# When the last norm table is made, how the early projections share banks, and when the first key is read back

**Profiler page.** One profiled execution on the slowest core, in us unless ns is written; L12 is line 12 of the kernel. 1 busy time (PEld: TensorE's weight loads), 2 busy tenths in 40 slices (PEclk: granted clock), 3 DMA queues, 4 the chain that ended last, 5 costly groups with the idle time before them and its releaser, 6 DMA issues.

```text
span 415.2 us, 13028 instructions; the slowest of 8 cores (413.5 to 415.2 us)
## 1 busy us (share of the span) xinstructions
PE 391.7 (94%) x5480; PEld 311.7 (75%) x5480; DVE 309.6 (75%) x874; ACT 155.4 (37%) x325; POOL 187.6 (45%) x166
## 2 busy tenths in 40 slices
PE   8976879999999999999999998999999989999997
PEld 3555666776777777767777663889999989999996
DVE  3989375868977977878888996666666666666675
ACT  1863345755655665656545586600000000000000
POOL 8400027886789899859959101022211101114332
PEclk9998569999999999999999999999999999999999
DMA  7348791341242331231210001300000000000111
GB/s 192 127 126 241 187 225 54 90 127 41 90 111 59 90 103 40 66 102 41 65 40 2 2 2 24 151 4 3 4 4 2 3 4 3 2 4 3 44 54 75
DMA packets 14341, 27.04 MB, mean 65 GB/s; under 512 B 1690, under 2 KB 10090, under 8 KB 14154
## 3 DMA queue, kind: packets, MB, share of 16 engines
q1 hardware_dynamic: 14246, 26.19, 21.6%
q10 hardware_dynamic: 36, 0.02, 0.0%
HBM read 16.78 MB, written 9.31 MB: 63 GB/s over the span
## 4 chain that ended last, share of the span: by engine, by line
PE 79%; DVE 15%; issue 3%; ACT 2%; DVEq 0%; ACTq 0%
PE ps_t L1220 14%; PE ps_t L1017 11%; PE ps_m L1220 11%; PE ps_o L1220 10%; PE ps_m L1003 10%; PE ps_o L1145 9%; DVE row_max L805 5%; PE ps_o L1042 2%; PE ps_o L1049 2%; PE ps_o L1162 2%; DVE sums L518 1%; DVE parts L822 1%; DVE stats L799 1%; DVE recip L882 1%; PE ps_k L1077 1%
## 5 line engine op out<-in xcount | busy, mean ns | idle before, releaser
L805 DVE TENSOR_REDUCE row_max<-ps_m 128x1 f32<-128x512 f32 x208 | 123.1, 636 | 40.6 <-PE ps_m L1003 40.3
L706 ACT ACTIVATE probs<-ps_t 128x512 f32<-128x512 f32 x177 | 96.6, 595 | 65.9 <-PE ps_t L1017 65.6
L518 POOL TENSOR_TENSOR sums<-probs 128x1024 f32<-128x1024 f32 x23 | 54.6, 2376 | 88.2 <-ACT probs L706 88.2
L1003 PE MATMUL ps_m<-kstack,qstack 96*128 96x256 f32 x384 | 85.2, 303 | 3.4 <-DVE row_max L805 3.4
L518 POOL TENSOR_TENSOR sums<-sums,probs 128x1024 f32<-128x1024 f32 x36 | 85.5, 2376 | 6.2 <-ACT probs L706 1.4
L1017 PE MATMUL ps_t<-qstack,kstack 98*128 98x256 f32 x354 | 80.3, 310 | 4.2 <-DVE norm L794 2.5
L1017 PEld LDWEIGHTS ps_t<-qstack,kstack 98*128 98x128 f32 x354 | 55.7, 194 | 23.9 <-issue 15.5
L1003 PEld LDWEIGHTS ps_m<-kstack,qstack 96*128 96x128 f32 x384 | 63.0, 199 | 7.9 <-DVE row_max L805 5.4
L612 POOL COPY state<-before 128x104 f32<-128x104 f32 x44 | 12.1, 274 | 104.9 <-DVE before L967 104.9
L1145 PE MATMUL ps_o<-probs,v 128*32 128x256 f32 x768 | 52.2, 388 | 0.0
L1220 PE MATMUL ps_o<-before,w_pairs 128*64 128x91 f32 x960 | 47.7, 241 | 0.0
(11 more groups left out here) (144 smaller groups left out, 464.9 us busy)
## 6 DMA issues: line engine op xcount, KB each, us to landing
parts_of_k_and_q<-parts SPq DMA_DIRECT2D x29, 256.0 KB, 3.2
kstack<-parts_of_k_and_q SPq DMA_DIRECT2D x17, 256.0 KB, 3.6
qstack<-parts_of_k_and_q SPq DMA_DIRECT2D x12, 256.0 KB, 3.1
kstack<-parts_of_k_and_q SPq DMA_DIRECT2D x17, 128.0 KB, 3.5
x_all<-x_dram SPq DMA_DIRECT2D x4, 512.0 KB, 8.0
w_later<-sweep_dram SPq DMA_DIRECT2D x1, 1728.0 KB, 8.0
qstack<-parts_of_k_and_q SPq DMA_DIRECT2D x12, 128.0 KB, 2.8
out_dram<-out_cols SPq DMA_DIRECT2D x3, 416.0 KB, 2.4
```

The lines of the kernel that those rows point to most:

```text
L518: engine.tensor_tensor(sums[:, place, :], first, probs[:, tile % P_RING, :], ALU.add).then_inc(s_add[adder], 1)
L706: nc.scalar.activation(probs[:, n % P_RING, 512 * half:512 * half + 512], score_bank(2 * n + half)[0][:, :], ACT.Exp, scale=SCALE).then_in ...
L805: vec.tensor_reduce(row_max[:, p % 2, w, half:half + 1], ps_m[m % M_RING][:, 0:n * L], AX.X, ALU.max).then_inc(s_mr, 1)
L1003: last = mm(ps_m[m % M_RING][:, L * k:L * k + L], qstack[0:PARTS, p % Q_RING, h, 128 * qt:128 * qt + 128], kstack[0:PARTS, PLACE[j], h, :] ...
```

**Old kernel.**

| | before |
|---|---|
| time, median of 3 runs | 418.64 us (417.99 to 418.91) |
| the profiled execution: its time, and its span on the slowest core | 416.97 us, 415.2 us |
| PE busy | 391.7 us (94%) |
| DVE busy | 309.6 us (75%) |
| ACT busy | 155.4 us (37%) |
| POOL busy | 187.6 us (45%) |
| chain that ended last, by engine | PE 79%, DVE 15%, issue 3%, ACT 2% |
| row maxima (L805) on that chain | 5% |
| PE waits for the norm table (L794) ahead of the scores | 2.5 us |
| granted clock by slices of 10.4 us, from 31.1 us | 0.8, 0.5, 0.6, then 0.9 or more |

**Task.**

```python
x = x + attention(_gn(x), w_in, b_in, w_out, b_out)   # layer 0
x = x + four_sweeps(_gn(x), w_down, w_up, w_right, w_left)   # layer 1

# attention: 4 samples of T = 26 images, 128 channels, L = 256 positions, 4 heads
q = xt @ wq.T + bq
kv = xt[:, idx]          # for each image its 3 or 4 neighbour images
k = kv @ wk.T + bk
v = kv @ wv.T + bv
scores = einsum('bthqd,bthkd->bthqk', qh, kh) / sqrt(dh) + key_bias
out = softmax(scores) @ vh

def _gn(v, G=32, eps=1e-5):       # mean and variance of each image and group of 4 channels
    return (g - m) / sqrt(s + eps)
```

**Change tried.** The statistics of images 11 to 19 move from slots -12 to -5 to slots -4 to 1, and the four stages of the third table from slots -5, -4, -3, -1 to 1, 2, 3, 4; its square root is taken in slot 4, between exponentials. TensorE no longer waits for it at slot 0 but at slot 5. The early projections become nine jobs, each of one or two parts (K or Q of an image) in one bank, ordered by when they are needed; before, a job was one image. Four jobs (before five) stand ahead of slot -12. The evictions go with them. On the DMA queue the first key (image 0) is read back right behind its own write, ahead of the other writes.

```diff
-PREP_SLOT = [None] * BY_SLOT + [-12, -10, -5, -4, 5, 13, 21, 29, 37, 45, 53, 61, 69]
...
+JOBS = [((KEY, 0),), ((ASKED, 2),), ((KEY, 4), (KEY, 5)), ((KEY, 6), (KEY, 7)), ((ASKED, 6), (KEY, 8)),
+        ((ASKED, 4), (KEY, 9)), ((ASKED, 7), (ASKED, 8)), ((ASKED, 10),), ((ASKED, 5), (KEY, 10))]
...
+JOB_SLOT = {-12: 4, -5: 5, -4: 6, -3: 7, -2: 8}
+HI_SLOT = {-11: 4, -4: 5, -3: 6, -2: 7, -1: 8}
+LO_SLOT = {-3: 5, -2: 6, -1: 7, 0: 8}
+G_SLOT = {-12: 8, -9: 9, -8: 10}
...
-K_WRITE_SLOT = [-40, None, None, None, -38, -37, -35, -31, -29, 0, 1] + [s + 4 for s in PREP_SLOT[EARLY:]]
-Q_WRITE_SLOT = [None, None, -39, None, -25, -1, -30, 3, 2, None, 3] + [s + 4 for s in PREP_SLOT[EARLY:]]
-STACK_SLOT = [-37, None, None, None, -34, -33, -32, -28, -1, 3, 6] + [s + 9 for s in PREP_SLOT[EARLY:]]
-QUERY_SLOT = [None, -36, -27, -24] + [max(8 * p - 22, Q_WRITE_SLOT[QUERY[p]] + 5) for p in range(4, OWN)]
...
+K_WRITE_SLOT = [-40, None, None, None, -37, -36, -35, -30, -28, 0, 2] + [s + 4 for s in _late]
+Q_WRITE_SLOT = [None, None, -38, None, -24, 2, -29, 1, 1, None, 1] + [s + 4 for s in _late]
+STACK_SLOT = [-39, None, None, None, -33, -32, -31, -26, -25, 4, 6] + [s + 9 for s in _late]
+QUERY_SLOT = [None, -34, -27, -1] + [max(8 * p - 22, Q_WRITE_SLOT[QUERY[p]] + 5) for p in range(4, OWN)]
...
-LAST_STAGES = {-5: 0, -4: 1, -3: 2, -1: 3}
-LAST_ROOT_SLOT = -2
+LAST_STAGES = {1: 0, 2: 1, 3: 2, 4: 3}
+LAST_ROOT_SLOT = 4
...
-STATISTICS = {-12: range(11, 12), -11: range(12, 13), -10: range(13, 14), -9: range(14, 15), -5: range(15, N)}
+STATISTICS = {-4: range(11, 12), -3: range(12, 13), -2: range(13, 14), -1: range(14, 15), 0: range(15, 17), 1: range(17, N)}
...
-            return ps_k if which >= Y_TABLE else ps_t[0] if which == 2 else ps_m[M_RING - 1]
+            return ps_k if which >= 2 else ps_m[M_RING - 1]
...
-            def hi_parts(j):
-                act.wait_ge(s_kq, jobs_until(j))
...
+            def hi_parts(n):
+                act.wait_ge(s_kq, n + 1)
+                for at, (kind, j) in enumerate(JOBS[n]):
...
                 if s == LAST_ROOT_SLOT:
                     square_root(2, TABLES[2])
+                if s == -1:
...
+                if s == -5:
+                    lo_parts(4)
...
-            k_and_q(4)
-            k_and_q(5)
-            k_and_q(6)
+            k_and_q(3)
...
-                        pe.wait_ge(s_lo, jobs_until(EARLY - 2))
-                        pe.wait_ge(s_norm, len(TABLES))
+                        pe.wait_ge(s_lo, EARLY_JOBS - 1)
...
                 if r == MAX_AT and live(i + 1) and i + 1 > 0:
+                    if i == 0:
+                        pe.wait_ge(s_norm, len(TABLES))
                     max_rows_product(i + 1, s)
                 if LAST_STAGES.get(s, 2) < 2:
-                    pe.wait_ge(s_lo, jobs_until(8))
+                    pe.wait_ge(s_v, EARLY - 1)
+                    pe.wait_ge(s_mc, 1)
                     group_average(2, LAST_STAGES[s], TABLES[2])
```

More of the change, by code:

```diff
@@ L107 @@
 URGENT = NEEDS[0] + 1
-BY_SLOT = max(KEYS[1]) + 1
-assert 0 not in KEYS[0] and QUERY[0] == 0 and QUERY[1] in KEYS[0] and BY_SLOT == 7
+assert QUERY[0] == 0 and KEYS[0] == [1, 2, 3] and QUERY[1] == 2 and sorted(KEYS[1]) == [0, 4, 5, 6]
 STACKS = [(QUERY[0], 1)] + [(j, 0) for j in KEYS[0]]
[L113 to L121, removed]
@@ L124 @@
-PREP_SLOT = [None] * BY_SLOT + [-12, -10, -5, -4, 5, 13, 21, 29, 37, 45, 53, 61, 69]
-AT = {s: j for j, s in enumerate(PREP_SLOT) if s is not None}
-EARLY = sum(s is None or s < 0 for s in PREP_SLOT)
-LO_AT = {s + 3: j for s, j in AT.items()}
+KEY, ASKED = range(2)
+JOBS = [((KEY, 0),), ((ASKED, 2),), ((KEY, 4), (KEY, 5)), ((KEY, 6), (KEY, 7)), ((ASKED, 6), (KEY, 8)),
+        ((ASKED, 4), (KEY, 9)), ((ASKED, 7), (ASKED, 8)), ((ASKED, 10),), ((ASKED, 5), (KEY, 10))]
+EARLY = 11
+EARLY_JOBS = len(JOBS)
@@ new lines @@
+JOBS += [((KEY, j), (ASKED, j)) if j in QUERY else ((KEY, j),) for j in range(EARLY, N)]
+JOB_OF = {part: n for n, job in enumerate(JOBS) for part in job}
+K_JOB = [(KEY, j) in JOB_OF for j in range(N)]
+Q_JOB = [(ASKED, j) in JOB_OF for j in range(N)]
+assert all(K_JOB[j] != ((j, 0) in STACKS) for j in range(N))
+assert all((j in QUERY) == (Q_JOB[j] or (j, 1) in STACKS) for j in range(N))
+JOB_SLOT = {-12: 4, -5: 5, -4: 6, -3: 7, -2: 8}
+HI_SLOT = {-11: 4, -4: 5, -3: 6, -2: 7, -1: 8}
+LO_SLOT = {-3: 5, -2: 6, -1: 7, 0: 8}
@@ L128 @@
+G_SLOT = {-12: 8, -9: 9, -8: 10}
+PREP_SLOT = {j: 5 + 8 * (j - EARLY) for j in range(EARLY, N)}
+for _j, _s in PREP_SLOT.items():
+    G_SLOT[_s], JOB_SLOT[_s + 1], HI_SLOT[_s + 2], LO_SLOT[_s + 3] = _j, *[EARLY_JOBS + _j - EARLY] * 3
 VALUE_SLOT = {-12: 0, -11: 1, -10: 2, -9: 3, -8: 4, -7: 5, -6: 6, -5: 7, -3: 8, -2: 9, -1: 10}
-VALUE_SLOT.update({s + 4: j for s, j in AT.items() if j >= EARLY})
+VALUE_SLOT.update({s + 4: j for j, s in PREP_SLOT.items()})
 COPY_SLOT = {s + 1: j for s, j in VALUE_SLOT.items()}
@@ L131 @@
 assert len(VALUE_SLOT) == len(COPY_SLOT) == N
-K_WRITE_SLOT = [-40, None, None, None, -38, -37, -35, -31, -29, 0, 1] + [s + 4 for s in PREP_SLOT[EARLY:]]
-Q_WRITE_SLOT = [None, None, -39, None, -25, -1, -30, 3, 2, None, 3] + [s + 4 for s in PREP_SLOT[EARLY:]]
-STACK_SLOT = [-37, None, None, None, -34, -33, -32, -28, -1, 3, 6] + [s + 9 for s in PREP_SLOT[EARLY:]]
-QUERY_SLOT = [None, -36, -27, -24] + [max(8 * p - 22, Q_WRITE_SLOT[QUERY[p]] + 5) for p in range(4, OWN)]
-assert all(STACK_SLOT[j] <= 8 * p - AHEAD for p in range(3, OWN) for j in KEYS[p] if K_JOB[j])
+_late = [PREP_SLOT[j] for j in range(EARLY, N)]
@@ L139 @@
+K_WRITE_SLOT = [-40, None, None, None, -37, -36, -35, -30, -28, 0, 2] + [s + 4 for s in _late]
+Q_WRITE_SLOT = [None, None, -38, None, -24, 2, -29, 1, 1, None, 1] + [s + 4 for s in _late]
+STACK_SLOT = [-39, None, None, None, -33, -32, -31, -26, -25, 4, 6] + [s + 9 for s in _late]
+QUERY_SLOT = [None, -34, -27, -1] + [max(8 * p - 22, Q_WRITE_SLOT[QUERY[p]] + 5) for p in range(4, OWN)]
+assert all(STACK_SLOT[j] <= 8 * p - AHEAD for p in range(1, OWN) for j in KEYS[p] if K_JOB[j])
 assert all(QUERY_SLOT[p] <= 8 * p - AHEAD for p in range(1, OWN))
@@ L161 @@
 MAX_AT = 5
-assert all((s - MAX_AT) % 8 == 0 for s in PREP_SLOT[EARLY:])
+assert all((s - MAX_AT) % 8 == 0 for s in PREP_SLOT.values())
 ACT_ROWS = 2
@@ L168 @@
 for _j in range(N):
-    _free = [k for k, m in enumerate(_busy) if PREP_SLOT[_j] is not None and 8 * LAST_USE[m] + 10 < PREP_SLOT[_j]]
+    _free = [k for k, m in enumerate(_busy) if _j >= EARLY and 8 * LAST_USE[m] + 10 < PREP_SLOT[_j]]
     _k = _free[0] if _free else len(_busy)
@@ L430, in units_until, with kq_bank @@
             return UNIT0[p + 1]
[L432 to L439, removed]
+        def kq_bank(n):
+            first, second, a, b = ps_o[0], ps_o[1], ps_t[0], ps_t[1]
+            return (first, second, first, a, b, first, b, a, first)[n] if n < EARLY_JOBS else ps_k
         def v_bank(j):
@@ L535, in _ @@
                         if s == slots[j] and (K_JOB, Q_JOB)[first // 2][j]:
-                            sp.wait_ge(s_lo, jobs_until(j))
+                            sp.wait_ge(s_lo, JOB_OF[first // 2, j] + 1)
                             sp.dma_start(parts_dram[j, first:first + 2].rearrange("k c l -> c k l"),
@@ L657, in stacked_hi @@
                 last.then_inc(s_sh, 1)
-            def hi_parts(j):
-                act.wait_ge(s_kq, jobs_until(j))
[L661 to L667, removed]
+            def hi_parts(n):
+                act.wait_ge(s_kq, n + 1)
+                for at, (kind, j) in enumerate(JOBS[n]):
+                    if (kind, j - PARTS_RING) in JOB_OF:
+                        act.wait_ge((s_wr, s_wq)[kind][j - PARTS_RING], 16)
+                    bias = (B_K, B_Q)[kind]
+                    last = nc.scalar.activation(parts[:, j % PARTS_RING, 2 * kind, :], kq_bank(n)[:, L * at:L * at + L],
                                                 ACT.Identity, bias=cst[:, bias:bias + 1])
@@ L681, in _ @@
             stacked_hi(5)
-            hi_parts(QUERY[1])
+            hi_parts(1)
             make_g(4)
+            make_g(5)
             stacked_hi(6)
+            make_g(6)
             stacked_hi(7)
[L686 to L690, removed]
+            make_g(7)
+            hi_parts(2)
+            hi_parts(3)
             for s in range(FIRST_SLOT, LAST_SLOT):
@@ L717, in _ @@
                     act.dma_start(stacked_max(p), max_rows[:, p % 2, :].bitcast(F32)).then_inc(s_mk[p % 2], 16)
[L718 to L721, removed]
+                if s in G_SLOT:
+                    make_g(G_SLOT[s])
+                if s in HI_SLOT:
+                    hi_parts(HI_SLOT[s])
                 if s in COPY_SLOT:
@@ L817, in stacked_lo, with lo_parts @@
                 last.then_inc(s_sl, 1)
-            def lo_parts(j):
-                dve.wait_ge(s_hi, jobs_until(j))
-                for k, bias in [(0, B_K)] * K_JOB[j] + [(1, B_Q)] * Q_JOB[j]:
+            def lo_parts(n):
+                dve.wait_ge(s_hi, n + 1)
```

(50 more changed lines are left out.)

**Estimate beforehand.** VectorE was taken as the bound before slot 0, with key reads holding slot -4. Slot 0 comes 9.5 us sooner, slots 0 to 4 give back 4 us: 5.5 us gained, 413.1 us, between 409.5 and 416.6.

**Outcome.** Change in run time: +0.38%.

The changed kernel takes 419.88 us (median of 9 runs, 418.88 to 420.57) against 417.99 us of the kernel before on the same chip. The ratio of the two is 1.0038, with a 95% interval of 1.0022 to 1.0055: slower, by 1.6 us at the ratio. The forecast was 413.1 us, between 409.5 and 416.6.

The account below looks back on a forecast made before the run.

Parts of the forecast that it names:

- Ahead of slot 0: Before the first exponentials: VectorE freed, key reads hold slot -4 until near 38.5 us, slot 0 near 46.5 us, 9.5 us sooner.
- That gives back 4 us: Slots 0 to 4: 11.6 us of VectorE work against 10.1 us now, plus hand-overs and table loads, lose 4 us.
- hand-overs: Slots 0 to 4: two passes of the last norm table through TensorE add about 1.5 us.
- table loads: Inside the exponentials: the square root costs two loads of 1.28 us, of which about 1 us holds the scores.
- the sum: Slots 0 to 4: VectorE's 11.6 us, about 1.5 us of hand-overs and about 1 us of table loads.
- the way to the other side: Slots 0 to 4: idle TensorE stays at half clock through the next query, losing some 11 us, near 420 us; slower 0.07.
- The other part: Ahead of slot 0: three pair evictions of 0.86 us move behind slot -5 or shrink; key reads gain well under a microsecond.

**Why the prediction was wrong.**

The main cause of the measured outcome is the last norm table, made between the first exponentials. It is a chain that goes VectorE, TensorE, VectorE, TensorE, VectorE, ScalarE, VectorE, and scores, maxima and exponentials stand behind it in the order of each engine's program. In the changed kernel slots 0 to 4 took 17.3 us and slots 5 to 7 took 8.2 us, before 10.2 and 4.9 us. With the table back ahead of attention, and every other part of the change kept (but for one projection job in another bank and one a slot later), they took 7.9 and 4.9 us, and the kernel ran at 0.9921 (0.9892 to 0.9950) of the time of the kernel before on its chip, where the changed kernel ran at 1.0038 (1.0022 to 1.0055).

- **Ahead of slot 0 the prediction held.** It said that VectorE would be freed but that the keys of the second query, which go through DRAM, would hold slot -4 at about 38.5 us, and that slot 0 would begin near 46.5 us, 9.5 us sooner. On the core that it read, slot -4 began at 39.57 us and slot 0 at 47.35 us, 8.6 us sooner; over the eight cores the median of slot 0 came 9.4 us sooner.

- **The step that failed: "That gives back 4 us".** It was the work and the waits that slots 0 to 4 get, priced at 11.6 us of VectorE's work, 1.5 us of hand-overs and 1 us of table loads, 14.1 us in all against 10.1 us before. They took 17.3 us over the cores (18.2 us on the one read), and slots 5 to 7, for which nothing was put down, took 3.3 us more. The give-back was 10.4 us against the 9.4 us won. On the core read VectorE was busy for 14.1 of the 18.2 us and idle for 4.1 us, where the sum had 11.6 and 2.5. Against the kernel with the table ahead of attention, slot 1 (the first group average) took 5.8 us instead of 1.3, slot 2 (the second) 5.3 instead of 2.2, and slot 4 (the square root) 3.8 instead of 2.0.

- **Work was added up where from slot 2 on a chain of waits had to be followed.** The sum took VectorE as the limit of all these slots. In slots 0 and 1 it was: on the core read it was busy for 6.9 of 7.0 us, while TensorE idled 3.23 us ahead of the first average. In the rest it was busy for 7.2 of 11.2 us. With the nine statistics moved to slot -5, which took five of them, 1.8 us, out of slots 0 and 1, slot 1 took 4.8 us and not 5.8, though GpSimd's first addition then held the first operation of the table for 1.2 to 1.4 us; slots 2 to 4 took that back, and slots 0 to 4 took 17.2 us in all.

- **Left out: GpSimd holds VectorE.** A multiplication of 9 columns took 1.82 us where it took 0.17 us before, on every core, and ended 0.01 us after GpSimd's addition beside it (59.01 and 59.00 us). With GpSimd's second and third addition cut to 8 columns it took 0.17 us, slots 0 to 4 took 16.5 us, and the cores with a granted clock above 0.96 had spans of 412.2 us, 3.7 us less than those of the changed kernel. The Trainium skill, page "SBUF — State Buffer", section "Who interferes with whom", says that a VectorE instruction with two SBUF inputs and a GpSimd instruction that reads SBUF exclude each other, the one that comes second waiting for the whole of the first. The trace agrees: the operation with one input in PSUM just ahead, 0.15 us, wasn't held, and the maxima from PSUM weren't either.

- **The table loads had the right size and a second effect that was not priced.** Both took 1.28 us, as the Trainium skill has it ("ScalarE activation tables: per-element evaluation and per-set limits", section "What a function is on this engine": 1283 ns). The prediction let about 1 us of them hold the scores. With the root replaced by a function that needs no load, slots 0 to 4 took 17.4 us, as much as with the loads, but slots 5 to 7 took 5.3 us and not 8.2, as the clock was back at its upper level between 61 and 66 us and not between 67 and 74, and the spans of such cores were 412.4 us, 3.6 us less than in the changed kernel.

- **The clock was named as the way to the other side and given too small a chance.** TensorE's granted clock fell to 0.50, its level of 1.2 GHz, at the wait of 3.23 us in slot 1, and on the core read it was there until about 73 us; before, it was back by 64 us. On the other seven cores it came back between 55 and 58 us and fell a second time between 59 and 64 us. Slots 5 to 7 took 4.9 us at the upper level and 8.2 to 8.5 us at the lower one, also side by side on two cores in one execution (4.90 and 8.25 us, in the kernel with matmuls put into that wait). The prediction gave "slower" 0.07 by a path that loses some 11 us and ends near 420 us; 10.4 us and 419.88 us were measured. The size fits better than the path: the clock accounts for the 3.3 us of slots 5 to 7, but the other 7.1 us are mostly waits, as the mean granted clock of slots 0 to 4 on the core read was 0.65, and 0.69 before.

- **The other part was judged as harmless, which is half right.** The new jobs shorten the stretch ahead of slot -12 by 1.6 us (first maxima at 26.14 and not 27.77 us), but that time goes into the wait for the keys, 5.5 us of idle VectorE, and their evictions come back behind it. With the table moved alone and the old jobs kept, slot 0 came at 44.6 us, 1.3 us sooner than with both, and the kernel stayed where it was (1.0008, 0.9993 to 1.0022). So the table's new place costs 10.8 us between slots 0 and 8 with the old jobs and 12.8 us with the new ones, but it wins 10.7 us ahead of slot 0 with the old jobs and only 6.9 us with the new ones.

What stays open: what each wait of slots 0 to 4 is worth by itself. Each cause taken away alone (matmuls in the wait of slot 1, no loads, no holding by GpSimd, no statistics) gave up to 1.0 us in its own slot and at most 0.8 us in the five slots together; no run took two away at once.

**What to carry to other kernels.**

A wait that is moved out of a stretch isn't removed: ask what stands beside it at its new place, whether the engines that hand it over have work queued behind it in order, and whether a third engine can hold one of them up, as GpSimd did here. A serial chain of small operations across engines is best put where the engines would wait for something else anyway; here the long wait ahead of its first average then fell in the time in which the second query's keys are read. And where a trace shows the clock falling at a wait of TensorE, price the wait with the work that follows it at the lower clock; here that was 3.3 us behind a wait of 3.23 us and the waits after it.

**What the runs showed of the hardware that was not expected.**

- VectorE's operation on 9 columns with two SBUF inputs took 0.17 us alone and up to 1.82 us beside a GpSimd addition of 128x1024 (2.35 us). Maxima from PSUM beside the same addition kept their time.
- Slots 5 to 7, the same instructions, took 4.88 us at a granted clock of 1.00 and up to 8.45 us at 0.50, 1.7 times as long.
- Cores of one execution differ by what their clock does: in the changed kernel spans went from 413.4 us (slot 8 at 69.2 us) to 418.1 us (slot 8 at 74.0 us), where the kernel before had 413.5 to 415.2 us. As the slowest core counts, such a spread costs by itself.
